# Queries folded 256 at a time, and a value projection with 32 stationary columns and a stage that turns it back

## The chip, the cores and the metric

The kernel runs on one core of one Trainium2 chip. The metric is the device time of one execution in microseconds (us); lower is better. TensorE (PE) multiplies a stationary operand, loaded by a weight load (PEld), with a moving operand that streams through, and writes PSUM banks. VectorE (DVE) and ScalarE (ACT) compute and empty the banks, GpSimd (POOL) issues the gathers, SyncE (SP) issues the other transfers. A matmul on 32-bit floats appears in the trace as two instructions, here called passes; a transpose is one.

## The reference

Sixteen images of 256 channels and 128 x 128 pixels go through a tokenizer, a linear attention layer and a feed-forward layer. Only the tokenizer's sampling attention matters here; the rest is named at the end.

```python
q_feat = bilinear_sample(feature_map, ref[:, :, None, :])[:, :, 0]      # 1024 queries of an image
queries = q_feat @ W_q.T
...                                                                      # 8 sampling points per query, from q_feat
sampled = bilinear_sample(feature_map, sampling_points)                  # [B, 1024, 8, 256]
keys = jnp.einsum('bnpc,dc->bnpd', sampled, W_k)
values = jnp.einsum('bnpc,dc->bnpd', sampled, W_v)
q = queries.reshape(B, Nq, NHEAD, dh)                                    # 8 heads of 32
k = keys.reshape(B, Nq, NHEAD, NHEAD, dh)
v = values.reshape(B, Nq, NHEAD, NHEAD, dh)
scores = jnp.einsum('bnhd,bnphd->bnhp', q, k) / jnp.sqrt(jnp.float32(dh))
attn = jax.nn.softmax(scores, axis=-1)
out = jnp.einsum('bnhp,bnphd->bnhd', attn, v).reshape(B, Nq, C)
...
h = h + attention(layernorm(h)); h = h + ffn(layernorm(h))
```

## The kernel before

The kernel never makes keys or values. It folds W_k into the queries: for each head, the query's 32 features times that head's slice of W_k give a vector of 256 channels (`qk`, L428), which is multiplied with the sampled pixels directly (`scores`, L457). After the softmax the sampled pixels are averaged per head (`weigh`, L469, result `accT`), and only this average goes through W_v (`tokens`, L479).

An image has 1024 queries, 64 groups of 16. One step takes four groups, 64 queries with their 512 samples; an image has 16 steps (k), in four quads of four (kap). The first and last quad are written out, a loop runs over the two between. Two steps make one tile of 128 queries. In a step PE runs, in this order: `qk(k)` into the two work banks; `turn_samples(k)` (transposes of the samples, L447); `turn_probs(k-1)`; `scores(k)`; `weigh(k-1)` into the work banks; `turn_chunk`, which turns one chunk of the next image's pixels (L420); and in even steps `tokens` of the tile that the previous step finished, again in work bank 0. So the two work banks serve folded queries, averages and tokens in turn, and each user waits until the one before has been copied out.

DVE's order in a step is: copies of the folded queries (L965, written with a stride of eight elements), copy of the turned probabilities (L972), the row maximum (L977), interpolation of step k + 1 (three of the four bilinear terms, twelve instructions, L946), normalising, the copy of half the turned pixel chunk (L926), and in even steps the copy of the tokens to `hbuf` (L990). ACT copies the turned samples, takes the exponentials, copies the averages to `accT`, computes the first bilinear term of step k + 1 and copies the other half of the pixel chunk.

SP loads pixel chunks in pairs (`xin`, two buffers), and stores the turned rows. The loads of a pair stand in its queue behind the stores of the pair before, and those wait for the copies by ACT and DVE. Tile by tile, POOL gathers the samples from the stored rows of the image.

`tokens` has the averages of a tile (128 queries, one head, taken out of `accT` with a stride of eight elements) as stationary operand and 32 columns of W_v as moving one; the result has queries on the partitions. After the last step of an image comes `finish`, a list of stages (`END_ORDER`): norm of `hbuf`, transposes, the attention and feed-forward layers of this image, the queries and sampling points of the next one, pixel chunks between them (T), and at the end the store of `hbuf`. The next sample begins on DVE with a wait for that store, because token copies write `hbuf`. The loop over images holds one sample and one `finish`.

## Time and profile before

| what | value |
|---|---|
| median of three runs | 9243.68 us (9231.51 to 9247.53) |
| the profiled execution, its span | 9274.9 us |
| PE busy | 7317.8 us, 79% |
| weight loads busy | 6237.3 us, 67% |
| DVE busy | 4207.9 us, 45% |
| ACT, POOL busy | 2465.1 and 2544.8 us, 27% each |
| granted TensorE clock, mean | 0.775 of full speed |

The span runs from the first to the last instruction of one profiled execution. Busy shares are means over stages with different limits. The chain of work that ended last follows the end back to what released each step of it; a line's share of that chain is time that stood on the path. The granted clock is 1.00 or 0.50 at any moment (2.4 or 1.2 GHz); a value between is the mean of a stretch.

### The profile page before, as it was taken

To read this page: it belongs to the slowest core of one execution; us is meant where nothing else is said; L and a number is where in the kernel's file an instruction comes from. 1 tells how busy PE (TensorE), PEld (TensorE's weight loads), DVE (VectorE), ACT (ScalarE), POOL (GpSimd) and SP (SyncE) were. 2 spreads that over 40 slices of the span, in tenths; PEclk is the share of its full clock that TensorE was granted. 3 is DMA by queue.
4 is the path that set the end of the run, shared out by engine and by line. 5 is a ranking of instruction groups with operands and counts; after the bars stand their busy time and mean duration, and the time that the engine had idled before them with its cause. 6 is when DMAs were issued, how large, how long until landed. Compare 5 with 4: busy or idle time off the path is not lost.

```text
span 9274.9 us, 114653 instructions
## 1 busy us (share of the span) xinstructions
PE 7317.8 (79%) x37248; PEld 6237.3 (67%) x37248; DVE 4207.9 (45%) x9982; ACT 2465.1 (27%) x6352; POOL 2544.8 (27%) x2436
## 2 busy tenths in 40 slices
PE   0488787878878788787878878788787888878888
PEld 0376675857768576675867758576685866758686
DVE  0244444453444444444453444444444454544444
ACT  0223222222222222222222222222222222222222
POOL 0041331413223142331413223132231422314140
PEclk9877778777777777778777787777777777687878
DMA  8554343433434344343433434344343443434130
GB/s 344 190 175 136 115 152 106 154 126 119 149 107 144 112 144 138 116 148 103 161 127 116 148 111 144 114 139 130 120 139 109 157 143 108 142 104 157 48 114 23
DMA packets 619952, 1236.35 MB, mean 133 GB/s; under 512 B 57233, under 2 KB 338257, under 8 KB 617425
## 3 DMA queue, kind: packets, MB, share of 16 engines
q0 software_dynamic: 184320, 604.13, 21.0%
q1 hardware_dynamic: 435152, 626.02, 19.5%
q8 instruction: 278, 4.55, 0.2%
q14 instruction: 202, 1.65, 0.1%
HBM read 877.61 MB, written 352.32 MB: 133 GB/s over the span
## 4 chain that ended last, share of the span: by engine, by line
PE 60%; DVE 17%; issue 7%; ACT 6%; DMA 6%; SPq 2%; another core or an unknown queue 1%; DVEq 1%; ACTq 0%; POOL 0%; POOLq 0%
PE bank L483 11%; PE bank L435 10%; PE bank L466 7%; DMA xin<-in_x 6%; DVE smp L946 6%; PE bank L690 5%; PE bank L697 5%; PE bank L556 5%; PE bank L420 4%; PE bank L447 3%; ACT probs L719 3%; ACT accT L719 2%; DVE smax L977 2%; PE bank L454 1%; PE bank L669 1%
## 5 line engine op out<-in xcount | busy, mean ns | idle before, releaser
L370 POOL DMA_INDIRECT xg<-pixel_rows,idx_now x2048 | 2275.1, 1111 | 3724.9 <-DVE smp L946 3156.1
L435 PE MATMUL bank<-queT,WKP 128*128 128x64 f32 (+1 forms) x8192 | 1406.8, 352 | 265.1 <-ACT accT L719 112.3
L946 DVE SCALAR_TENSOR_TENSOR smp<-xg,wgt,smp 128x256 f32<-128x256 f32 x3072 | 1240.4, 479 | 826.8 <-ACT smp L719 733.4
L435 PEld LDWEIGHTS bank<-queT,WKP 128*128 128x128 f32 x8192 | 1367.7, 265 | 311.1 <-issue 228.9
L420 PE MATMUL bank<-consts,xin 128*128 128x128 f32 x4096 | 711.3, 327 | 925.8 <-DMA xin<-in_x 529.8
L420 PEld LDWEIGHTS bank<-consts,xin 128*128 128x128 f32 x4096 | 572.8, 170 | 1039.3 <-issue 540.1
L483 PE MATMUL bank<-WV,accT 128*128 128x32 f32 x4096 | 997.3, 414 | 45.7 <-ACT accT L719 45.0
L483 PEld LDWEIGHTS bank<-WV,accT 128*128 128x128 f32 x4096 | 984.0, 334 | 66.5 <-ACT accT L719 65.9
L719 ACT ACTIVATE smpT<-bank 128x512 f32<-128x512 f32 x544 | 324.4, 598 | 2535.9 <-PE bank L447 2509.4
L466 PE MATMUL bank<-smpT,qkT 128*128 128x128 f32 x4096 | 874.9, 373 | 0.0
L965 DVE COPY qkT<-bank 128x512 f32<-128x512 f32 x512 | 534.3, 1089 | 684.9 <-PE bank L435 684.9
L466 PEld LDWEIGHTS bank<-smpT,qkT 128*128 128x128 f32 x4096 | 784.6, 268 | 29.9
L719 ACT ACTIVATE probs<-bank,nmax 128x128 f32<-128x128 f32 x1024 | 362.6, 366 | 1380.6 <-DVE nmax L978 1380.6
L926 DVE COPY xrow<-bank 128x512 f32<-128x512 f32 x512 | 351.9, 687 | 724.8 <-PE bank L420 721.5
L370 POOL DMA_INDIRECT xg<-pixel_rows,qidx x256 | 243.2, 950 | 1290.1 <-issue 849.1
L474 PE MATMUL bank<-probs,smp 128*128 128x128 f32 x4096 | 576.3, 301 | 14.0 <-DVE probs L972 14.0
L474 PEld LDWEIGHTS bank<-probs,smp 128*128 128x128 f32 x4096 | 563.0, 220 | 17.4 <-issue 17.4
L447 PE MATMUL bank<-consts,smp 128*128 128x128 f32 x2048 | 423.5, 363 | 156.9 <-DVE smp L946 156.9
L977 DVE TENSOR_REDUCE smax<-bank 128x4 f32<-128x512 f32 x256 | 177.1, 692 | 770.3 <-PE bank L466 770.3
L719 ACT ACTIVATE big<-bank,cols 128x512 f32<-128x512 f32 x384 | 264.8, 702 | 882.9 <-PE bank L690 759.8
L447 PEld LDWEIGHTS bank<-consts,smp 128*128 128x128 f32 x2048 | 348.8, 202 | 187.6 <-DVE smp L946 147.9
L697 PE MATMUL bank<-W,big 128*128 128x256 f32 x2048 | 450.6, 381 | 24.9 <-ACT big L719 24.9
(141 smaller groups left out, 8046.1 us busy)
## 6 DMA issues: line engine op xcount, KB each, us to landing
xin<-in_x SPq DMA_DIRECT2D x512, 512.0 KB, 6.3
pixel_rows<-xrow SPq DMA_DIRECT2D x512, 512.0 KB, 4.4
pixel_rows<-xg SPq DMA_DIRECT2D x16, 4096.0 KB, 75.4
xg<-pixel_rows,idx_now POOLq DMA_INDIRECT x2048, 4.7
out<-hbuf SPq DMA_DIRECT2D x16, 1024.0 KB, 5.9
xg<-pixel_rows,qidx POOLq DMA_INDIRECT x256, 3.7
W<-in_w SPq DMA_DIRECT2D x2, 1024.0 KB, 8.4
WQKV<-in_wqkv SPq DMA_DIRECT2D x1, 768.0 KB, 5.4
```

The costliest lines, as they stand in the source:

```text
L370: nc.gpsimd.indirect_dma_start(out=xg[:, slot, r, :], out_offset=None, in_=pixel_pairs, in_offset=bass.IndirectOffsetOnAxis(ap=index, axis ...
L420: last = tr(rows_bank[r][:, (rr * CH + h) * P:(rr * CH + h + 1) * P], xin[i][:, h, row * W:(row + 1) * W], ident)
L435: last = mm(work_bank[h][:, n * HQ:(n + 1) * HQ], WKP[:, n, h * P:(h + 1) * P], queT[:, n * DH // P, bass.ds(k * HQ, HQ)], start=True, sto ...
L447: last = tr(smpT_bank[pr][:, (g * CH + h) * P:(g * CH + h + 1) * P], smp[:, kap, 2 * pr + g, h * P:(h + 1) * P], ident)
L466: last = mm(o_, qkT[:, hf, h, g * GQ:(g + 1) * GQ, :], smpT[:, hf, g, h, :], start=False, stop=h == CH - 1)
L474: last = mm(work_bank[pr][:, (g * CH + h) * P:(g * CH + h + 1) * P], smp[:, kap, 2 * pr + g, h * P:(h + 1) * P], probs[:, 1, kap % 2, 2 * ...
L483: last = mm(work_bank[0][:, n * DH:(n + 1) * DH], accT[:, h, :, n], WV[:, h, n * DH:(n + 1) * DH], start=h == 0, stop=h == CH - 1)
L556: last = mm(bk[0:m, :], wt[:, h, cc:cc + m], src[:, h, c2 * TC:(c2 + 1) * TC], start=h == 0, stop=h == CH - 1)
L697: last = mm(bk[:, i * C:(i + 1) * C], hid[:, j, (2 * v + i) * P:(2 * v + i + 1) * P], W2[:, j, :], start=j == 0, stop=j == HID // P - 1)
L719: return nc.scalar.activation(o_, i_, f, **kw)
L946: ins = v.scalar_tensor_tensor(dst, xg[:, slot, k // 2, (k % 2) * C:(k % 2 + 1) * C], w(k), dst, ALU.mult, ALU.add)
L965: v.tensor_copy(qkT[:, hf, h, :, :].rearrange("p q n -> p n q"), work_bank[h][:].rearrange("p (n q) -> p n q", n=NH)).then_inc(qk_copied, 1)
```

## The change

Folded queries: `qk` now computes two heads for the 256 queries of a whole quad, so that each 128 x 128 weight meets 256 moving columns instead of 64. Four such calls make a quad's folded queries. The first quad's four calls stand ahead of its first step, each waiting for the copies of the one before; in the steps of the first three quads a call works for the quad after. The result has two buffers of a quad each, in `big`, which the end stages use for their own tensors; its layout is head-major, the copies write runs of 16 elements, and the masks follow the layout. The former buffer's place as scratch (`wk_raw`, `spread`) is taken by `tokT`.

Value projection: `accT` is laid out with queries innermost. `tokens` takes 32 columns of W_v as stationary operand and streams 128 queries; four heads go to four groups of 32 output partitions of the work bank. The result has features on the partitions and goes to `tokT`. A new first stage of `finish`, `tok`, turns it back with 16 transposes into four banks, which DVE and ACT copy to `hbuf` in turn. DVE's wait for the output store moves into that stage. `weigh` waits for the copies that `qk` waited for in its place, and the quads are written out on all engines instead of looped.

```diff
+NQUAD = NHALF // RING
+QQ = RING * HG * GQ
...
-END_ORDER = ("norm1", "T", "xaT", "qin", "T", "qfT", "norm2", "qproj", "T", "xnT", "T", "qkv", "qhidden", "T", "ek",
+END_ORDER = ("tok", "norm1", "T", "xaT", "qin", "T", "qfT", "norm2", "qproj", "T", "xnT", "T", "qkv", "qhidden", "T", "ek",
...
-        qkT = sb("qkT", [P, 2, CH, HQ, NH])
+        tokT = sb("tokT", [P, CH, NQ])
...
-        accT = sb("accT", [P, CH, P, NH])
+        accT = sb("accT", [P, CH, NH, P])
...
+        qkT = big[:].rearrange("p a n -> p (a n)").rearrange("p (u h g n q) -> p u h g n q", u=2, h=CH, g=QQ // GQ, n=NH)
...
-        qfT = accT[:].rearrange("p h q n -> p h (q n)")
-        spread = qkT[:].rearrange("p a h q n -> p a (h q n)").rearrange("p a (t n) -> p a t n", t=NT)
+        qfT = accT[:].rearrange("p h n q -> p h (n q)")
+        spread = tokT[:].rearrange("p a (t n) -> p a t n", t=NT)
...
-            quad(0, first=True, last=False)
-            with engine.Fori(1, NHALF // RING - 1) as u:
-                quad(u, first=False, last=False)
-            quad(NHALF // RING - 1, first=False, last=True)
+            for u in range(NQUAD):
+                quad(u, first=u == 0, last=u == NQUAD - 1)
...
-                def qk(k, kap, u):
-                    if not isinstance(k, int) or k >= 2:
-                        pe.wait_ge(acc_copied, b * (2 * NHALF) + k * 2 - 2)
-                    if kap % 2 == 1:
-                        pe.wait_ge(tok_copied, b * NT + u * 2 + kap // 2)
+                def qk(step, k):
+
+                    if k is None:
+                        if step:
+                            pe.wait_ge(qk_copied, b * (2 * NHALF) + step * 2)
+                    else:
+                        if k >= 2:
+                            pe.wait_ge(acc_copied, b * (2 * NHALF) + k * 2 - 2)
+                        pe.wait_ge(qk_copied, b * (2 * NHALF) + step * 2)
+                        if k % 2 == 1:
+                            pe.wait_ge(tok_copied, b * NT + k // 2)
+                    u, f = step // RING, step % RING
                     for h in range(CH):
-                        for n in range(NH):
-                            last = mm(work_bank[h][:, n * HQ:(n + 1) * HQ], WKP[:, n, h * P:(h + 1) * P],
-                                      queT[:, n * DH // P, bass.ds(k * HQ, HQ)], start=True, stop=True)
+                        for i in range(2):
+                            n = 2 * f + i
+                            last = mm(work_bank[h][:, i * QQ:(i + 1) * QQ], WKP[:, n, h * P:(h + 1) * P],
+                                      queT[:, n * DH // P, u * QQ:(u + 1) * QQ], start=True, stop=True)
                         last.then_inc(qk_done, 1)
...
-                    pe.wait_ge(qk_copied, b * (2 * NHALF) + k * 2 + 2)
+                    pe.wait_ge(qk_copied, b * (2 * NHALF) + (k // RING + 1) * RING * 2)
                     pe.wait_ge(exp_done, b * NHALF + k)
                     for g in range(HG):
                         o_ = score_bank[:, g * P:(g + 1) * P]
                         mm(o_, same_q[:], far_q[:], start=True, stop=False)
                         for h in range(CH):
-                            last = mm(o_, qkT[:, hf, h, g * GQ:(g + 1) * GQ, :], smpT[:, hf, g, h, :], start=False, stop=h == CH - 1)
+                            last = mm(o_, qkT[:, (k // RING) % 2, h, kap * HG + g, :, :].rearrange("p n q -> p (n q)"), smpT[:, hf, g, h, :],
+                                      start=False, stop=h == CH - 1)
...
                 def weigh(k, kap):
                     pe.wait_ge(probT_copied, b * NHALF + k + 1)
+                    pe.wait_ge(qk_copied, b * (2 * NHALF) + min(k + 1 + RING + 1, NHALF) * 2)
+                    if k >= 1:
+                        pe.wait_ge(acc_copied, b * (2 * NHALF) + 2 * k)
+                    if k >= 2 and k % 2 == 0:
+                        pe.wait_ge(tok_copied, b * NT + k // 2)
...
                 def tokens(t):
                     pe.wait_ge(acc_copied, b * (2 * NHALF) + t * 4 + 4)
-                    for n in range(NH):
+                    for a in range(CH):
                         for h in range(CH):
-                            last = mm(work_bank[0][:, n * DH:(n + 1) * DH], accT[:, h, :, n], WV[:, h, n * DH:(n + 1) * DH],
-                                      start=h == 0, stop=h == CH - 1)
+                            for j in range(4):
+                                n = a * 4 + j
+                                last = mm(work_bank[0][j * DH:(j + 1) * DH, a * P:(a + 1) * P], WV[:, h, n * DH:(n + 1) * DH], accT[:, h, n, :],
+                                          start=h == 0, stop=h == CH - 1)
                     last.then_inc(tok_done, 1)
 
                 def quad(u, first, last):
+                    if first:
+                        for step in range(RING):
+                            qk(step, None)
                     for kap in range(RING):
                         k = u * RING + kap
                         have = not (first and kap == 0)
-                        qk(k, kap, u)
+                        if not last:
+                            qk(k + RING, k)
                         turn_samples(k, kap)
...
+                def s_tok():
+                    for v in range(NT // 2):
+                        pe.wait_ge(tok_copied, b * NT + 2 * v + 2)
+                        bk = ring.take(hb_copied, b * 4 + v + 1)
+                        for i in range(2):
+                            for h in range(CH):
+                                last = tr(bk[:, (i * CH + h) * P:(i * CH + h + 1) * P], tokT[:, h, (2 * v + i) * P:(2 * v + i + 1) * P], ident)
+                        last.then_inc(hb_done, 1)
+
                 def s_xaT():
-                    pe.wait_ge(tok_copied, (b + 1) * NT)
+                    ring.copied(hb_copied, b * 4 + 4)
                     turn_tokens(xa, xa_ready, NT, xaT_done, xaT_copied, b)
...
-                            src = work_bank[pr][:].rearrange("p (g h q n) -> p h g (q n)", g=2, h=CH, n=NH)[:, h]
-                            last = fn(accT[:, h, q0:q0 + 2 * GQ, :].rearrange("p (g q) n -> p g (q n)", g=2), src, ACT.Copy)
+                            src = work_bank[pr][:].rearrange("p (g h n q) -> p h n g q", g=2, h=CH, n=NH)[:, h]
+                            last = fn(accT[:, h, :, q0:q0 + 2 * GQ].rearrange("p n (g q) -> p n g q", g=2), src, ACT.Copy)
...
+                def s_tok():
+                    for i in (1, 3):
+                        act.wait_ge(hb_done, b * 4 + i + 1)
+                        act.wait_ge(hb_copied, b * 4 + i)
+                        fn(hbuf[:, 2 * i:2 * i + 2, :].rearrange("p t c -> p (t c)"), banks("hb", i), ACT.Copy).then_inc(hb_copied, 1)
...
-                def copy_qk(k, kap):
-                    hf = kap % 2
-                    if not isinstance(k, int) or k >= 2:
-                        dve.wait_ge(scores_done, b * NHALF + k - 1)
+                def copy_qk(step):
+                    u, f = step // RING, step % RING
+                    if u >= 2:
+                        dve.wait_ge(scores_done, b * NHALF + (u - 1) * RING)
                     for h in range(CH):
-                        dve.wait_ge(qk_done, b * (2 * NHALF) + k * 2 + h + 1)
-                        v.tensor_copy(qkT[:, hf, h, :, :].rearrange("p q n -> p n q"),
-                                      work_bank[h][:].rearrange("p (n q) -> p n q", n=NH)).then_inc(qk_copied, 1)
+                        dve.wait_ge(qk_done, b * (2 * NHALF) + step * 2 + h + 1)
+                        v.tensor_copy(qkT[:, u % 2, h, :, 2 * f:2 * f + 2, :].rearrange("p g n q -> p n g q"),
+                                      work_bank[h][:].rearrange("p (n g q) -> p n g q", n=2, q=GQ)).then_inc(qk_copied, 1)
...
                 def copy_tokens(t):
                     dve.wait_ge(tok_done, b * NT + t + 1)
-                    v.tensor_copy(hbuf[:, t, :], work_bank[0][:, 0:C]).then_inc(tok_copied, 1)
+                    v.tensor_copy(tokT[:, :, t * P:(t + 1) * P], work_bank[0][:, 0:C].rearrange("p (a q) -> p a q", a=CH)).then_inc(tok_copied, 1)
 
                 def quad(u, first, last):
                     if first:
-                        dve.wait_ge(out_stored, b * 16)
+                        for step in range(RING):
+                            copy_qk(step)
                         interp(0, 0, 0)
                         interp(0, 0, 1)
...
-                        copy_qk(k, kap)
+                        if not last:
+                            copy_qk(k + RING)
...
+                def s_tok():
+                    dve.wait_ge(out_stored, b * 16)
+                    for i in (0, 2):
+                        dve.wait_ge(hb_done, b * 4 + i + 1)
+                        if i:
+                            dve.wait_ge(hb_copied, b * 4 + i)
+                        v.tensor_copy(hbuf[:, 2 * i:2 * i + 2, :].rearrange("p t c -> p (t c)"), banks("hb", i)).then_inc(hb_copied, 1)
...
-                run = {"norm1": norm(0, hbuf, xa_ready, lambda: (tok_copied, (b + 1) * NT)),
+                run = {"tok": s_tok, "norm1": norm(0, hbuf, xa_ready, lambda: (hb_copied, b * 4 + 4)),
```

## Rows read from the trace of the kernel before

**Rows 1.** The page: span, and the chain that ended last by line.
```profile
span 9274.9 us, 114653 instructions
...
PE bank L483 11%; PE bank L435 10%; PE bank L466 7%; DMA xin<-in_x 6%; DVE smp L946 6%; PE bank L690 5%; PE bank L697 5%; PE bank L556 5%; PE bank L420 4%; PE bank L447 3%; ACT probs L719 3%; ACT accT L719 2%; DVE smax L977 2%; PE bank L454 1%; PE bank L669 1%
```

**Rows 2.** L977 alone, 2180 to 2470: count, durations, first and last start.
```profile
L977 DVE TENSOR_REDUCE smax<-bank x15: 691/692/692, 2182.9 to 2469.6; 128x4 f32<-128x512 f32 x15
```

**Rows 3.** Timeline of one pair: start us, us, engine, line, operation.
```profile
2264.91 0.69 DVE L977 TENSOR_REDUCE smax<-bank 128x4 f32<-128x512 f32 x1 [1.73 <-PE bank L466]
...
2268.99 4.84 DVE L946 SCALAR_TENSOR_TENSOR smp<-xg,wgt,smp 128x256 f32<-128x256 f32 x12 [3.18 <-ACT smp L719]
...
2274.56 0.68 DVE L926 COPY xrow<-bank 128x512 f32<-128x512 f32 x1
2274.57 0.60 ACT L719 ACTIVATE smpT<-bank 128x512 f32<-128x512 f32 x1 [1.13 <-PE bank L447]
...
2277.38 0.29 PE L464 MATMUL bank<-far_q,same_q 128*128 128x128 bf16 x1 [2.03 <-DVE qkT L965]
...
2281.86 0.69 DVE L977 TENSOR_REDUCE smax<-bank 128x4 f32<-128x512 f32 x1 [4.21 <-PE bank L466]
...
2284.93 1.09 PE L420 MATMUL bank<-consts,xin 128*128 128x128 f32 x8 [0.61 <-DMA xin<-in_x]
...
2293.72 0.42 DVE L990 COPY hbuf<-bank 128x256 f32 x1 [1.52 <-PE bank L483]
...
2294.29 7.08 PE L435 MATMUL bank<-queT,WKP 128*128 x32 [0.72 <-DVE hbuf L990]
...
2306.08 1.95 PE L474 MATMUL bank<-probs,smp 128*128 128x128 f32 x16
2306.28 0.69 DVE L977 TENSOR_REDUCE smax<-bank 128x4 f32<-128x512 f32 x1 [1.59 <-PE bank L466]
```

**Rows 4.** The chain in order of time, 2265 to 2390: start, us, what.
```profile
2276.58 8.23 DMA xin<-in_x
```

**Rows 5.** Windows: stretch, us, busy PE, PEld, DVE, ACT, POOL, clock, DMA.
```profile
2268.60:2272.40 3.80, 3.80 (x34) 3.80 (x35) 3.41 (x9) 1.91 (x5) 0.52 (x1) 1.00 0.00 0
2272.40:2277.30 4.90, 1.72 (x12) 1.01 (x10) 4.87 (x10) 1.19 (x2) 4.16 (x3) 0.91 0.38 84
2277.30:2281.80 4.50, 4.42 (x21) 4.24 (x22) 0.35 (x1) 0.00 (x0) 3.41 (x4) 0.50 0.92 308
...
2285.90:2293.60 7.70, 7.67 (x34) 7.54 (x32) 6.22 (x15) 1.57 (x4) 4.17 (x3) 0.77 0.22 79
2294.30:2301.40 7.10, 7.10 (x34) 7.10 (x35) 1.12 (x1) 0.00 (x0) 4.93 (x6) 0.50 0.87 286
2301.40:2306.30 4.90, 4.90 (x34) 4.55 (x33) 1.81 (x3) 1.20 (x2) 0.00 (x0) 0.77 0.16 52
```

**Rows 6.** Groups by line and shape: count, busy us, mean ns, idle.
```profile
L435 PEld LDWEIGHTS bank<-queT,WKP 128*128 128x128 f32 x8192 | 1367.7, 265 | 311.1 <-issue 228.9 <-ACT accT L719 52.7 <-DVE hbuf L990 27.3
...
L483 PE MATMUL bank<-WV,accT 128*128 128x32 f32 x4096 | 997.3, 414 | 45.7 <-ACT accT L719 45.0
...
L474 PE MATMUL bank<-probs,smp 128*128 128x128 f32 x4096 | 576.3, 301 | 14.0 <-DVE probs L972 14.0
...
L965 DVE COPY qkT<-bank 128x512 f32<-128x512 f32 x512 | 534.3, 1089 | 684.9 <-PE bank L435 684.9
...
L697 PE MATMUL bank<-W,big 128*128 128x256 f32 x2048 | 450.6, 381 | 24.9 <-ACT big L719 24.9
...
L926 DVE COPY xrow<-bank 128x512 f32<-128x512 f32 x512 | 351.9, 687 | 724.8 <-PE bank L420 721.5 <-DVE wsel L1207 3.3
```

**Rows 7.** Timeline at the start of an image's sample.
```profile
2153.27 7.06 PE L435 MATMUL bank<-queT,WKP 128*128 128x64 f32 x32 [5.81 <-issue]
2155.34 4.84 DVE L946 SCALAR_TENSOR_TENSOR smp<-xg,wgt,smp 128x256 f32<-128x256 f32 x12 [6.14 <-DMA out<-hbuf]
```

**Rows 8.** Timeline at the end of an image's sample.
```profile
2477.33 7.82 PE L483 MATMUL bank<-WV,accT 128*128 128x32 f32 x32 [0.75 <-ACT accT L719]
```

17 lines of the change are left out of this document (8 added, 9 removed).

## The prediction

> **What bounds the kernel now.** I read the page first: the span is 9274.9 us, and the chain that ended last runs mostly over PE lines, with L483 (value projection, 11%) and L435 (folded queries, 10%) at its head [rows 1]. These are the two lines that the change rewrites. Shares don't tell what a shorter line gives back, so I then look at the step, the unit that repeats. I call S the instant at which the row maximum (L977) starts, which is when the scores are done. In one image fifteen such starts lie between 2182.9 and 2469.6 [rows 2]: 14 steps, 40.96 us for a pair. The timeline splits a pair: from an odd step's S (2264.91) to the even one's (2281.86) 16.95 us, from there to the next odd one's (2306.28) 24.42 us [rows 3]. A sample has sixteen steps: one first step, seven of the short kind and seven of the long kind.
>
> In the long kind almost everything is one serial chain. The odd step's S releases exponentials, first terms and interpolation (done 8.92 us after S: 2268.99 + 4.84); DVE then copies the turned pixels (from S + 9.65 to S + 10.33) [rows 3]; only then does SP store them and issue the next load, which arrives 8.23 us after its issue at S + 11.67 [rows 4], at S + 19.9. The chunk of the even step waits for it and takes 1.09 us [rows 3]. Behind it on PE stand tokens (7.7 us), the copy, the folded queries (7.1 us at a granted clock of 0.50, against 3.8 us at 1.00 in the other kind of step), and from there 4.9 us to the next S [rows 3, 5]. So both rewritten lines lie on the loop in the long step. In the short step the folded queries run while DVE interpolates; only their two copies are late: the scores start at 2277.38, although the samples were copied at 2275.17 [rows 3].
>
> **Folded queries, steady state.** Now 32 passes a step (8 heads, 2 halves, 2 passes each) of 64 columns, held by a weight load of 167 ns each (1367.7 / 8192) [rows 6]. After: 8 passes of 256 columns. L697 moves 256 columns against a 128-column weight at 450.6 / 2048 = 0.220 us a pass [rows 6]: 8 x 0.22 = 1.8 us. Its windows are dense; scaled by the ratio of the two clock rows, 7.10 / 3.80 = 1.87 [rows 5], the low clock makes it 3.3 us. The queries now belong to step k + 4, so no score waits for this step's copy.
>
> Short step (seven): the scores can start some 0.2 us after the sample copy, 2.0 us earlier than 2277.38. They take 4.4 us at clock 0.50 [rows 5] and 2.4 in the odd step (2303.85 to 2306.28, the L474 row of rows 3 standing right behind them). S to S is then 12.9 to 14.95; I take 14.5, nearer the cold row, because PE's lull before the scores (1.72 busy of 4.90 us [rows 5]) stays. Gain 2.4 each. The first step has the same copy on its path: gain 2.0.
>
> Long step with folded queries (five: steps 3 to 11): odd qk still waits for the token copy, and DVE does that copy behind interpolation, normalising and the pixel copy of the step. This is the new late thing: in the before, tokens ended after all of these (copy at 2293.72, S + 11.86 [rows 3]); now DVE is free for it at S + 10.4, whatever tokens take. Tokens: chunk done at S(odd) + 21.1, which is S(even) + 6.6; 32 passes of 128 columns. The nearest row is L474, 128 columns at 1.95 us for 16 passes at the high clock [rows 3]: 3.9 us; times 1.87, 7.3 us at the low one. No row has 32-column weights beside each other, so below these it may go to a quarter, if four column positions run at once. I take 3.9, since the clock was high when tokens began (0.77 over the block, which fell within it [rows 5]). Tokens end at S + 10.5, qk starts at 11.2 (0.57 from copy start to qk [rows 3]), takes 3.3 cold, then 4.9 to 6.9 (scores cold): 19.4 to 21.4. I take 19.8. Gain 4.6 each.
>
> Why cold: the tokens block was followed by 0.50 [rows 5], and in the new order PE idles before qk. The Trainium skill, TensorE: Matmul & The Clock Gate, section on HAM oscillation, says that idle gaps between bursts send PE back to half clock; this speaks against the change, which makes such a gap. The trace agrees in kind: after the stretch with 1.72 us of work in 4.90 the granted clock was 0.50 [rows 5]. By that rule the scores too would be cold in these five steps, 21.4 instead of 19.8, and the time 16 x 5 x 1.6 = 128 us more.
>
> Long steps of the last quad (two, 13 and 15): no folded queries follow, so nothing waits for the token copy: tokens end at S + 10.5, 0.2 more, 4.9 to S: 15.6; I take 16. Gain 8.4 each.
>
> **Start of a sample.** Now qk runs from 2153.27 while DVE waits 6.14 us for the output store; interpolation ends at 2155.34 + 4.84 = 2160.18, 6.9 us after qk began [rows 7]. After: four folded-query steps, each waiting for the copies of the one before (both work banks are shared), ahead of the interpolation on DVE. A step is 1.8 to 3.3 us plus the last copy, 0.69 (a plain copy, L926) to 1.09 (today's strided one, L965 [rows 6]), plus some 0.3 of hand-over: 2.8 to 4.7. Two cold, two warm with the short copy: 15.0; with 4.84 behind it 19.8, so 12.9 us later than now (9 to 16.7). The store wait moves behind the sample and is covered by it.
>
> **End of a sample.** The last tokens, 7.82 us alone on PE [rows 8], become 3.9: gain 3.9. The new stage adds, between token copy and first norm, four bank copies in turn on DVE and ACT, each waiting for the one before: two of 0.69 and two of 0.60 [rows 3, 6], four hand-overs of 0.2: 3.4; 16 transposes run beside them. Cost 3.5 (3 to 5).
>
> **Covered, taken at nothing.** The two copies (1.4 to 2.2 us) that the short step keeps on DVE: they end before S, since DVE is done with pixels at S + 10.3 and scores at S + 14.5. The added waits of weigh: all were met a step earlier. Accumulator copies on ACT keep 128x256. Gathers: unchanged, far ahead in a 34 us pair. Writing the quads out instead of looping: no row prices it; I take zero.
>
> **Sum** per image: +12.9 - 2.0 - 7 x 2.4 - 5 x 4.6 - 2 x 8.4 - 3.9 + 3.5 = -46.1. Sixteen images: -738 on the span of 9274.9, so 8537. The profiled span lies 31.2 above the median of the three timed runs (9243.68); taking that off, 8505.
>
> **Rivals.**
> Column positions run side by side: tokens take 1.0 (3.9 / 4). The five long steps gain only 0.2 more (DVE's token copy holds them), the last two 2.0 each (interpolation at S + 8.9 holds them, 14.0), the end 2.9: 7.9 more per image, 8380. For: weights of 32 columns go to four separate output quarters. Against: no row shows it. The Trainium skill, TensorEngine Tiling (Array Packing), section Tiling Modes, says that tiles work independently and in parallel; no run here shows it yet.
>
> High clock all through: short steps 12.9, long ones 17.7, start +9, last two 15: -76 per image, 8030. For: passes become longer and denser. Against: PE waits more.
>
> Tokens serial at the low clock (7.3): tokens end at S + 13.9, so the long steps are 22.8 and 19.0, the end gains 0.5: -22 per image, 8900. For: the clock fell within the token block now.
>
> Slower: the narrow passes don't overlap each other. Each then costs its whole duration, between L474's 301 and L483's 414 ns [rows 6]: 9.6 to 13.2 us of tokens. Each us beyond 3.9 costs 5 + 2 + 1 = 8 us per image, so the gain is gone from 9.7 us (0.30 a pass); at 13.2 it is +28 per image, 9695. For: the array changes shape twice per block, and the same page says that a change of tiling mode drains the engine (no row here shows it). Against: everywhere else in the trace passes overlap (L474 141 ns apart at 301 ns long).
>
> It does not do what it says: if the matmuls were not faster with 256 columns; L697's 0.220 speaks against it. With everything at the low clock and serial tokens the sum is about zero, 9240.
>
> **How the numbers follow.** Chances: forecast 0.42, side by side 0.27, high clock 0.08, serial cold tokens 0.12, slower 0.07, no change 0.04. The range takes the first two with the bounds of clock and start, and most of the fourth: 8150 to 8850. Faster by over 0.2% (about what a measurement can tell from no change) 0.89, within it 0.03, slower 0.08.
>
> **What would show it.** Right: folded queries at about 0.22 us a pass; pairs near 34 us; in odd steps DVE's token copy right behind its pixel copy, and PE waiting for it; a burst of 13 to 18 us at an image's start; some 4 us between last token copy and first norm. Wrong: the load of pixels still last before tokens, token blocks above 7 us, gaps between quads, or a granted clock well above or below 0.7 in the sample.

## The result and the profile after

The changed kernel takes 8217.39 us (median of four runs, 8199.04 to 8223.11) against 9243.46 (9231.51 to 9247.53): a ratio of 0.8888, with the interval 0.8875 to 0.8901. It gained 1026 us; the forecast was 738 of gain and 8505 us.

The page of after: the span, two rows of busy time and the chain that ended last, as in [rows 1].

```profile
span 8211.5 us, 99457 instructions
PE 5621.6 (68%) x31360; PEld 4339.5 (53%) x31360; DVE 4042.4 (49%) x10014; ACT 2488.2 (30%) x6384; POOL 2381.2 (29%) x2436
DVE smp L981 11%; PE bank L475 6%; PE bank L719 6%; PE bank L726 5%; PE bank L576 5%; PE bank L444 5%; DMA xin<-in_x 4%; PE bank L421 4%; ACT probs L748 3%; ACT accT L748 2%; POOL xg L371 2%; PE bank L456 2%; ACT smp L748 2%; DMA xg<-pixel_rows,qidx 2%; DVE smax L1012 2%
```

The value projection (now L500), 11% of the chain before, is not among these fifteen; the folded queries (L444) fell from 10% to 5%, and the interpolation on DVE (L981) leads. The groups by line and shape (passes x count, busy us and mean ns of one, idle time before them and what ended it) show what the two lines cost now:

```profile
L444 PE MATMUL bank<-queT,WKP 128*128 128x256 f32 x2048 | 636.3, 464 | 416.6 <-DVE tokT L1025 206.9 <-ACT accT L748 81.6 <-issue 74.3
L1000 DVE COPY big<-bank 128x512 f32<-128x512 f32 x512 | 342.1, 686 | 377.7 <-PE bank L444 377.7
L500 PE MATMUL bank<-accT,WV 128*32 128x128 f32 x4096 | 188.9, 343 | 27.6 <-ACT accT L748 27.6
```

A narrow pass costs 188.9 / 4096 = 0.046 us of PE, where a pass of the old form cost 0.24 [rows 6]. From start to end it takes 343 ns, not much less than the 414 of before [rows 6], so passes lie over each other. Of the idle time before the folded queries, 206.9 us now end with the copy of the tokens, L1025: the wait that the prediction named.

The timeline of one long step of after (start, duration, operation, idle time before it and its releaser), between two starts of the row maximum, L1012, which answers to L977 in [rows 3]:

```profile
2009.88 0.69 DVE L1012 TENSOR_REDUCE smax<-bank 128x4 f32<-128x512 f32 x1 [2.06 <-PE bank L475]
...
2013.84 4.84 DVE L981 SCALAR_TENSOR_TENSOR smp<-xg,wgt,smp 128x256 f32<-128x256 f32 x12 [3.07 <-ACT smp L748]
...
2014.07 1.09 PE L421 MATMUL bank<-consts,xin 128*128 128x128 f32 x8 [2.45 <-DMA xin<-in_x]
...
2015.09 1.67 PE L500 MATMUL bank<-accT,WV 128*32 128x128 f32 x32
...
2019.41 0.68 DVE L961 COPY xrow<-bank 128x512 f32<-128x512 f32 x1
...
2020.01 0.41 DVE L1025 COPY tokT<-bank 128x256 f32<-128x256 f32 x1
...
2020.48 3.78 PE L444 MATMUL bank<-queT,WKP 128*128 128x256 f32 x8 [3.72 <-DVE tokT L1025]
...
2029.01 0.69 DVE L1012 TENSOR_REDUCE smax<-bank 128x4 f32<-128x512 f32 x1 [1.96 <-PE bank L475]
```

Tokens are done at 2016.76 (2015.09 + 1.67). DVE is then in the interpolation until 2018.68, normalises, does its pixel copy, and reaches the token copy at 2020.01; PE stands still for 3.72 us. The clock is low before this wait begins: it fell at 2015.43, inside the token block, soon after the 2.45 us in which PE had waited for the pixel load. The same stretch in windows (length; busy time of PE, PEld, DVE, ACT, POOL; granted clock, DMA share, GB/s): tokens, wait, folded queries, scores.

```profile
2015.00:2016.80 1.80, 1.76 (x34) 1.21 (x32) 1.80 (x6) 0.48 (x1) 0.09 (x1) 0.62 0.69 272
2016.80:2020.40 3.60, 0.00 (x0) 0.00 (x0) 3.57 (x9) 0.00 (x0) 2.99 (x3) 0.50 0.33 100
2020.40:2024.10 3.70, 3.62 (x9) 2.80 (x10) 0.71 (x2) 0.00 (x0) 2.79 (x4) 0.50 0.86 257
2024.10:2029.00 4.90, 4.65 (x35) 4.38 (x34) 1.38 (x2) 1.20 (x2) 2.49 (x4) 0.84 0.85 270
```

Where the time came from, as means in us over the fifteen images that have a following one. Steps are measured between starts of the row maximum (S). The start of a sample runs from the feed-forward layer's last addition of its bias to the first S, and the end from the last S to the first norm statistics. The finish lies between these two, and its mean is over the fourteen images whose finish is of full length.

| per image | before | after | gain | forecast gain |
|---|---|---|---|---|
| start of the sample | 19.3 | 27.1 | -7.8 | -12.9 |
| first step | 15.5 | 13.5 | 2.0 | 2.0 |
| seven short steps, each | 16.6 | 13.9 | 2.7 | 2.4 |
| five long steps, each | 24.5 | 18.4 | 6.1 | 4.6 |
| last two long steps, each | 24.5 | 13.8 | 10.7 | 8.4 |
| end of the sample | 16.6 | 12.1 | 4.5 | 0.4 |
| finish | 219.4 | 221.3 | -1.9 | 0 |
| sum | 558.6 | 491.4 | 67.2 | 46.1 |

Sixteen times 67.2 is 1075, beside 1063 between the two profiled spans.

### The profile page after: what moved, and what is told of

It is laid out like the page before. It is cut to its first block, busy times and chain, and to the rows that moved or that the text cites. A ratio compares the mean times of both kernels' runs of the same rounds, so it can differ in the third digit from the quotient of the medians.

```text
span 8211.5 us, 99457 instructions
## 1 busy us (share of the span) xinstructions
PE 5621.6 (68%) x31360; PEld 4339.5 (53%) x31360; DVE 4042.4 (49%) x10014; ACT 2488.2 (30%) x6384; POOL 2381.2 (29%) x2436
## 4 chain that ended last, share of the span: by engine, by line
PE 46%; DVE 22%; issue 12%; ACT 9%; DMA 6%; POOL 2%; SPq 1%; another core or an unknown queue 1%; DVEq 0%; ACTq 0%; POOLq 0%
DVE smp L981 11%; PE bank L475 6%; PE bank L719 6%; PE bank L726 5%; PE bank L576 5%; PE bank L444 5%; DMA xin<-in_x 4%; PE bank L421 4%; ACT probs L748 3%; ACT accT L748 2%; POOL xg L371 2%; PE bank L456 2%; ACT smp L748 2%; DMA xg<-pixel_rows,qidx 2%; DVE smax L1012 2%
## 5 line engine op out<-in xcount | busy, mean ns | idle before, releaser
L371 POOL DMA_INDIRECT xg<-pixel_rows,idx_now x2048 | 2105.5, 1028 | 3230.7 <-DVE smp L981 2665.2
L981 DVE SCALAR_TENSOR_TENSOR smp<-xg,wgt,smp 128x256 f32<-128x256 f32 x3072 | 1238.6, 478 | 718.5 <-ACT smp L748 718.5
L444 PE MATMUL bank<-queT,WKP 128*128 128x256 f32 x2048 | 636.3, 464 | 416.6 <-DVE tokT L1025 206.9
L475 PE MATMUL bank<-smpT,big 128*128 128x128 f32 x4096 | 763.8, 339 | 0.0
L444 PEld LDWEIGHTS bank<-queT,WKP 128*128 128x128 f32 x2048 | 447.8, 230 | 567.7 <-DVE tokT L1025 188.0
L475 PEld LDWEIGHTS bank<-smpT,big 128*128 128x128 f32 x4096 | 692.8, 239 | 25.6
L1000 DVE COPY big<-bank 128x512 f32<-128x512 f32 x512 | 342.1, 686 | 377.7 <-PE bank L444 377.7
L489 PE MATMUL bank<-probs,smp 128*128 128x128 f32 x4096 | 502.6, 276 | 12.5 <-DVE probs L1007 12.5
L489 PEld LDWEIGHTS bank<-probs,smp 128*128 128x128 f32 x4096 | 480.0, 193 | 16.3 <-DVE probs L1007 16.3
L719 PE MATMUL bank<-big,W 128*128 128x512 f32 x1024 | 464.7, 613 | 0.0
L748 ACT ACTIVATE xrow<-bank 128x512 f32<-128x512 f32 x512 | 311.7, 609 | 485.3 <-PE bank L421 484.9
```

The source lines that it names most:

```text
L371: nc.gpsimd.indirect_dma_start(out=xg[:, slot, r, :], out_offset=None, in_=pixel_pairs, in_offset=bass.IndirectOffsetOnAxis(ap=index, axis ...
L444: last = mm(work_bank[h][:, i * QQ:(i + 1) * QQ], WKP[:, n, h * P:(h + 1) * P], queT[:, n * DH // P, u * QQ:(u + 1) * QQ], start=True, sto ...
L475: last = mm(o_, qkT[:, (k // RING) % 2, h, kap * HG + g, :, :].rearrange("p n q -> p (n q)"), smpT[:, hf, g, h, :], start=False, stop=h == ...
L489: last = mm(work_bank[pr][:, (g * CH + h) * P:(g * CH + h + 1) * P], smp[:, kap, 2 * pr + g, h * P:(h + 1) * P], probs[:, 1, kap % 2, 2 * ...
L719: last = mm(bk[:], W1[:, h, j * P:(j + 1) * P], xaT[:, h, c2 * TC:(c2 + 1) * TC], start=h == 0, stop=h == CH - 1)
L748: return nc.scalar.activation(o_, i_, f, **kw)
```

## The experiments

My theory at this point: the long step is held by the token copy on DVE behind interpolation and pixel copy, and by the low clock that the wait leaves behind; the column positions run side by side; the rest of the gain is the fold. All ratios below are to the kernel before.

**Each half alone.** Without the swap (folding kept; queries stationary again but contiguous, tokens straight to `hbuf`, no `tok` stage):

```diff
...
-                                last = mm(work_bank[0][j * DH:(j + 1) * DH, a * P:(a + 1) * P], WV[:, h, n * DH:(n + 1) * DH], accT[:, h, n, :],
...
+                            last = mm(work_bank[0][:, n * DH:(n + 1) * DH], accT[:, h, n, :], WV[:, h, n * DH:(n + 1) * DH],
...
-                    v.tensor_copy(tokT[:, :, t * P:(t + 1) * P], work_bank[0][:, 0:C].rearrange("p (a q) -> p a q", a=CH)).then_inc(tok_copied, 1)
...
+                    v.tensor_copy(hbuf[:, t, :], work_bank[0][:, 0:C]).then_inc(tok_copied, 1)
...
```

> The changed kernel with the operand swap undone: tokens has the queries as stationary operand again (now without a stride, since the averages keep their new layout) and 32 columns of W_v as moving one, the result goes straight to hbuf, and the turn-back stage is gone. Folded queries stay at 256. Theory (the stride made the old block 7.7 us; without it a block takes about 4; the token copy and the stage bound what the swap can give): long steps +0.9, last two long ones +2, end -0.9 per image, about 8217 + 122 = 8340. Rival (the block is slow because its moving operand is narrow): it stays near 7.7 us, long steps +4, about 8600.

Without the fold (swap kept, 64 queries a pass and a step's own queries again; the copies of the folded queries keep their short form):

```diff
...
-                                      queT[:, n * DH // P, u * QQ:(u + 1) * QQ], start=True, stop=True)
+                                      queT[:, n * DH // P, k * HQ:(k + 1) * HQ], start=True, stop=True)
...
```

> The changed kernel with the folding undone: 64 queries per weight load, within each step, as before (the copies keep their short form, the swap and the turn-back stage stay). Theory (the value projection alone gains little in the long steps, because the folded queries then wait for the token copy behind interpolation and still take 7.1 us cold): short steps 16, long ones about 23, total about 8950. Rival (the gains of the two parts add, and tokens' 6.2 us come off every long step): about 8450.

Measured: 8543.74 without the swap (0.9232, 0.9214 to 0.9249), 8835.21 without the fold (0.9551, 0.9533 to 0.957). Fold alone gains some 710 us, swap alone some 420, both 1026; the parts overlap by about 100. The overlap doesn't lie in the five long steps: there the fold alone gains 2.9 us a step, the swap alone 1.8, and both together 6.1, more than their sum. It lies in the short steps (2.5 and 1.5, together 2.7; the run without the fold keeps the shorter copies) and at the end of the sample (4.3 and 4.5, together 4.5). The run without the swap came 200 us over what I expected, nearer to the rival's 8600; the run without the fold came 115 below. A long step without the swap, from its timeline:

```profile
2083.89 6.87 PE L498 MATMUL bank<-WV,accT 128*128 128x32 f32 x32
...
2090.80 0.42 DVE L1025 COPY hbuf<-bank 128x256 f32<-128x256 f32 x1 [5.18 <-PE bank L498]
...
2091.28 3.65 PE L444 MATMUL bank<-queT,WKP 128*128 128x256 f32 x8 [0.52 <-DVE hbuf L1025]
```

I had taken the contiguous 32-column block at its high-clock price. Over the run it takes 3.66 to 6.88 us, where the strided block of before took 7.6 to 7.8: starts of passes lie 0.115 us apart at the high clock and 0.215 at the low one. Of the 128 blocks 10 ran at the high clock throughout and 48, as the one shown, at the low one; in 70 the clock fell within the block, PE at work since it had stood idle ahead of it. The folded queries behind start low in all 75 long steps. Making the weight load contiguous is thus only part of what the swap gives. Without the fold the low clock stands over all or part of the folded queries in 74 of 75 long steps (6.8 us in the mean for 32 passes), and the token copy is what most of their idle time waits for:

```profile
L436 PE MATMUL bank<-queT,WKP 128*128 128x64 f32 x8192 | 1378.4, 347 | 662.5 <-DVE tokT L1012 476.5 <-ACT accT L735 106.6 <-issue 75.8
```

**One column position.** All heads write the same 32 output partitions, so no two passes have column positions of their own. The values of three heads in four are left out of the result; the number of passes is the same, in another order:

```diff
...
-                        for h in range(CH):
-                            for j in range(4):
+                        for j in range(4):
+                            for h in range(CH):
...
-                                last = mm(work_bank[0][j * DH:(j + 1) * DH, a * P:(a + 1) * P], WV[:, h, n * DH:(n + 1) * DH], accT[:, h, n, :],
+                                last = mm(work_bank[0][0:DH, a * P:(a + 1) * P], WV[:, h, n * DH:(n + 1) * DH], accT[:, h, n, :],
...
```

> The changed kernel with all four heads of a tokens block sent to the same 32 output partitions instead of four groups (the other partitions keep what stood there, so the value projection of three heads in four is left out of the result; the number of passes, their columns and weights are the same). Theory (the block takes 1.5 us because four column positions run at once): a block goes to 3.5 us or more, about 0.11 a pass, last two long steps and the end +2 each, about 8340. Rival (a pass with 32 stationary columns is cheap by itself): 1.5 us, 8217 within 0.3%.

Measured: 8218.71 (0.8882, 0.8866 to 0.8898), the time of the change itself; I had expected 120 more. The group of its passes, and a long step:

```profile
L500 PE MATMUL bank<-accT,WV 128*32 128x128 f32 x4096 | 571.6, 308 | 28.7 <-ACT accT L748 28.5
```

```profile
2006.51 4.71 PE L500 MATMUL bank<-accT,WV 128*32 128x128 f32 x32
...
2011.25 0.43 DVE L1025 COPY tokT<-bank 128x256 f32<-128x256 f32 x1 [1.34 <-PE bank L500]
...
2011.73 1.99 PE L444 MATMUL bank<-queT,WKP 128*128 128x256 f32 x8 [0.52 <-DVE tokT L1025]
```

Side by side is real: 571.6 / 188.9 = 3.0 times in PE time, 0.140 against 0.046 us a pass. These are means over both clocks; at the high clock a block takes 3.68 us here and 1.08 in after, 3.4 times. In the sampling steps it is worth next to nothing: from the first S to the last, 231.7 us an image here and 230.7 in after. The block, 4.9 us in the mean of the five long steps, fills what was a wait; the folded queries start 1.8 us later (S + 12.6 against 10.8), but because PE worked until then they run at the high clock (1.99; 70 of 75 below 2.2), and the long step is 18.7 beside 18.4. In the last two long steps, where I had expected 2 us more, the mean is 13.8 as in after (14.9 and 12.6, against 13.8 and 13.9): the longer block is paid for by the scores, whose last 4 us before S run at a clock of 1.00, against 0.84 and 0.69 in after. The end of the sample is 2.6 longer (I had expected 2), the start 1.5. With 1.0 in the steps, these 5.1 us an image come back in the finish (216.2 instead of 221.3), a place that this edit doesn't touch. There the two kernels differ in when the clock comes up. Two windows each (27 to 37 and 37 to 45 us behind the first norm statistics) in after, of a long finish (223.2) and of a short one (216.6):

```profile
2254.06:2264.06 10.00, 9.14 (x44) 8.75 (x42) 8.94 (x30) 0.21 (x1) 0.00 (x0) 0.50 0.53 176
2264.06:2272.06 8.00, 8.00 (x16) 3.63 (x16) 3.79 (x7) 1.76 (x3) 0.00 (x0) 0.75 0.00 0
2759.18:2769.18 10.00, 9.14 (x53) 7.55 (x52) 8.97 (x30) 0.59 (x2) 0.00 (x0) 0.81 0.61 203
2769.18:2777.18 8.00, 7.67 (x38) 4.62 (x37) 5.66 (x11) 3.51 (x7) 0.00 (x0) 1.00 0.05 17
```

In the first window the clock is at 0.50 in the long finish and at 0.81 in the short one, with PE busy for 9.14 us in both. Short finishes (below 217.5) are 4 of 14 in after and 12 of 14 here. Two windows of one run can't show what sets that moment, so the cause stays open, and the equal total is no proof that the positions are worth nothing. For the sampling steps, their own times show it.

**Does the token copy hold the long step?** Tokens go to the bank of the turned probabilities, so the folded queries no longer wait for their copy; the next turning of probabilities does:

```diff
...
-                        if k % 2 == 1:
-                            pe.wait_ge(tok_copied, b * NT + k // 2)
...
+                    if k >= 2 and k % 2 == 0:
+                        pe.wait_ge(tok_copied, b * NT + k // 2)
...
-                                last = mm(work_bank[0][j * DH:(j + 1) * DH, a * P:(a + 1) * P], WV[:, h, n * DH:(n + 1) * DH], accT[:, h, n, :],
+                                last = mm(probT_bank[j * DH:(j + 1) * DH, a * P:(a + 1) * P], WV[:, h, n * DH:(n + 1) * DH], accT[:, h, n, :],
...
```

> The changed kernel, but tokens writes the bank of the turned probabilities instead of work bank 0, so that the next step's folded queries no longer wait for the token copy (the turning of probabilities waits for it instead). Theory (the token copy, queued on VectorE behind interpolation, holds the five long steps): folded queries start right after tokens, the 3.7 us wait is gone, long steps 18.4 -> about 16.3 us, total 8217 - 5 x 16 x 2.1 = about 8050. Rival (the pixel load or the low clock holds these steps): the wait is replaced by another of the same length, 8217 within 0.3%.

Measured: 8002.78 (0.8658, 0.8636 to 0.868), some 50 below what I expected. Its long step:

```profile
2056.98 1.94 PE L498 MATMUL bank<-accT,WV 128*32 128x128 f32 x32
...
2058.84 2.19 PE L442 MATMUL bank<-queT,WKP 128*128 128x256 f32 x8
...
2060.99 0.41 DVE L1023 COPY tokT<-bank 128x256 f32<-128x256 f32 x1
```

The folded queries start behind the tokens without a wait, ahead of the copy, and take 2.3 us in the mean; the five long steps fall from 18.4 to 15.0. That the copy held them is shown. The last two long steps rise from 13.8 to 15.7: there the turning of the probabilities now waits for the copy.

**Is it the low clock?** Three matmuls of 512 columns (six passes) into the idle work bank, between tokens and folded queries:

```diff
...
+                            if not last:
+                                for _ in range(3):
+                                    mm(work_bank[1][:], WQKV[:, 0, 0:P], WQKV[:, 0, 0:TC], start=True, stop=True)
...
```

> The changed kernel with three extra matmuls of 512 columns behind each tokens block of the first three quads, written to a work bank that is free and overwritten next: TensorE is busy during the wait for the token copy. Nothing of the result changes. Theory (the wait drops the clock, and the folded queries behind it take 3.8 us at 0.50 instead of 2.0): long steps 18.4 -> about 17.1, total about 8115. Rival (the clock falls for what lies before, or the extra work delays the folded queries): 8217 or more.

Measured: 8186.8 (0.8847, 0.8816 to 0.8878). In a long step:

```profile
2036.82 1.83 PE L500 MATMUL bank<-accT,WV 128*32 128x128 f32 x32
2038.58 2.84 PE L526 MATMUL bank<-WQKV 128*128 128x512 f32 x6
2039.38 0.41 DVE L1028 COPY tokT<-bank 128x256 f32<-128x256 f32 x1
2041.26 1.89 PE L444 MATMUL bank<-queT,WKP 128*128 128x256 f32 x8
```

The folded queries take 1.9 us in 74 of 75 long steps, where 46 of 75 were near 3.8 in after: with PE at work instead of idle, the clock is up when they begin. But the wait for the copy isn't always what lowered it. In 30 of those 46 steps of after the clock was low already when the tokens ended, as in the step shown, and the wait only kept it there; in 16 it fell during the wait. With the filler it was low at the end of the tokens in 43 of 75 steps, and rose while the filler ran. The total came 70 us over what I expected: the filler also delays the folded queries (their start goes from S + 10.8 to S + 11.5), so only 0.9 a step is left, and the start of the sample gives 1.9 back.

**Does the pixel load hold the long step?** The load of a buffer goes behind the store of the same buffer in SP's queue instead of behind both stores:

```diff
...
+                    if after is not None:
+                        load(*after, i)
...
```

> The changed kernel with another order of SyncE's queue: each chunk's load stands right behind the store of the same buffer's chunk, so the first chunk of a pair no longer waits for the second store of the pair before. Theory (in the five long steps the token copy is last, not the pixel load): tokens begin earlier (S + 6.7 -> about 4.5), the wait for the token copy grows by as much (2.4 -> 4.5 us), folded queries still start at S + 10.8 and the long steps stay at 18.4 within 0.3; what the end stages save on their own chunks, some 3 us per image, gives about 8170. Rival (the load is still the last thing in these steps): long steps about 16.5, total about 8040.

Measured: 8257.88 (0.8921, 0.8892 to 0.8951), 40 us slower than the change, though the first image's first S comes 44 us sooner; I had expected 8170. Its long step:

```profile
1979.32 0.69 DVE L1016 TENSOR_REDUCE smax<-bank 128x4 f32<-128x512 f32 x1 [2.21 <-PE bank L479]
...
1982.91 1.08 PE L504 MATMUL bank<-accT,WV 128*32 128x128 f32 x32 [0.96 <-ACT accT L752]
...
1989.46 0.41 DVE L1029 COPY tokT<-bank 128x256 f32<-128x256 f32 x1
1989.92 3.78 PE L448 MATMUL bank<-queT,WKP 128*128 128x256 f32 x8 [5.94 <-DVE tokT L1029]
...
1998.54 0.69 DVE L1016 TENSOR_REDUCE smax<-bank 128x4 f32<-128x512 f32 x1 [1.95 <-PE bank L479]
```

Tokens begin 3.1 us sooner (S + 3.6 instead of 6.7), and all of it turns into waiting: 5.9 us, with the folded queries at S + 10.6 as before, now nearly always at the low clock throughout (3.8 us in 73 of 75). Here it is the wait for the copy that lowers the clock: in all 75 steps it is at 1.00 until the tokens end and at 0.50 when the folded queries begin. The long step is 19.1. So the load is not last in the changed kernel; the copy is.

**The start of the sample.** DVE interpolates between its copies of the first quad's four calls, instead of behind all of them, and the first call for the second quad goes behind the first step's scores on PE:

```diff
...
+                        if not have:
+                            qk(k + RING, k)
...
-                        for step in range(RING):
-                            copy_qk(step)
+                        copy_qk(0)
+                        copy_qk(1)
...
```

> The changed kernel with another order at the start of a sample: VectorE interpolates between the copies of the four folded-query calls, and the call for the second quad stands behind the first step's scores. Theory (the start is a serial chain: burst of 12.5 us, then 4.8 us of interpolation): interpolation goes into the hand-over gaps, 3.5 us less per image, 8217 - 56 = about 8160. Rival (what the start saves is given back in the first step, because the gathers or ScalarE are late): 8217 within 0.2%.

Measured: 8097.34 (0.8751, 0.8722 to 0.8779): the start falls from 27.1 to 22.3 and the first step from 13.5 to 11.6, in all 6.7 us, where I had expected 3.5. Together with the own bank:

> Both edits at once: tokens in the bank of the turned probabilities, and interpolation between the copies at the start. The theories of the two say that they touch different stretches and add: about 8050 - 56 = 7990. Rival (they share a limit): no better than the better one alone.

7892.34 (0.8538, 0.8517 to 0.856). The two gains, 215 and 120 us, add up nearly in full: 325 of 335.

**Own bank only where it pays.** As the last run, but the last quad keeps the work bank for its tokens:

```diff
...
+                    tb = probT_bank if t < (NHALF - RING) // 2 - 1 else work_bank[0]
...
```

> Tokens in the bank of the turned probabilities in the first three quads only, in the last quad in work bank 0 as in the changed kernel, and interpolation between the copies at the start. Theory (where no folded queries follow, the own bank only makes the turning of probabilities wait: 13.85 -> 15.3 in the two last long steps): these go back to 13.85, 2 x 16 x 1.5 = 48 us less than the 7892 of both edits, about 7845. Rival: the slower last steps come from elsewhere, 7892 within 0.2%.

7861.38 (0.8483, 0.8459 to 0.8507); the last two long steps are back at 13.9. With the early load besides:

> The kernel with the bank by quad and the interleaved start, and the loads of the pixel chunks moved forward in SyncE's queue as well. Theory (with the token copy out of the way the pixel load is last in the long steps): long steps 15.1 -> about 14, end stages some 3 us less per image, about 7845 - 16 x (5 x 1.1 + 3) = 7710. Rival (VectorE's own order bounds both kinds of step at about 14 to 15 already): 7800.

7757.42 (0.8382, 0.8362 to 0.8403), the best of all, 460 us below the changed kernel. Its long step:

```profile
1884.27 1.08 PE L505 MATMUL bank<-accT,WV 128*32 128x128 f32 x32 [0.96 <-ACT accT L755]
1885.28 2.00 PE L446 MATMUL bank<-queT,WKP 128*128 128x256 f32 x8
...
1890.82 0.41 DVE L1033 COPY tokT<-bank 128x256 f32<-128x256 f32 x1
```

The same early load that cost 40 us gives 104 here; in both, 44 us sooner at the first image's first S are counted in. With the copy off the path the load is last, and the long step falls from 15.2 to 14.0. Tokens begin 3.1 us sooner (S + 3.6 instead of 6.7), so of these 1.2 reach the step. I had expected 7710 in all, and 7800 if VectorE's own order bounds the step; the time lies between.

**Writing the quads out.** The kernel before with its loop over the two inner quads written out:

```diff
...
-            with engine.Fori(1, NHALF // RING - 1) as u:
-                quad(u, first=False, last=False)
...
+            for u in range(NHALF // RING):
+                quad(u, first=u == 0, last=u == NHALF // RING - 1)
```

> The kernel before with the four quads of a sample written out instead of looped, and nothing else. Theory (the loop's turns cost nothing on the path): 9243 within 0.2%. Rival (each turn of the loop stalls an engine by 1 to 2 us): three turns per image, 50 to 90 us less; or, with more code to fetch, more.

9216.51 (0.9954, 0.9935 to 0.9972). I had taken zero; it is 42 us less than the 9258 of the runs of before beside it. Of 4.3 us per image in its profile 1.1 lie between the first and the last S, 0.5 in the end, and 2.7 in the finish, which this edit doesn't touch: 11 of 14 finishes are short here, 4 of 14 in before. How writing out the loop shifts the moment at which the clock comes up there, stays open.

## Why the prediction was right, and where its terms were off

**Right in mechanism, low in size.** The measured 8217 lies 288 us under the forecast and 67 over the lower bound: nearly all terms that missed were too pessimistic. The folded queries became short passes, the token copy behind DVE's interpolation, normalising and pixel copy became the new late thing in five of seven long steps, and PE waits for it. The places in time agree: tokens begin at S + 6.7 (forecast 6.6), folded queries at S + 10.8 (11.2). That these take 3.2 us in the mean (3.3) is luck: the forecast is for the low clock throughout, and the mean is made of 46 steps near 3.8, 20 near 2.0 and 9 between. A pass of the folded queries takes 0.25 us at the high clock (1.99 / 8) and 0.31 in the mean (636.3 / 2048), where the prediction had 0.22. The first step and the short steps gave 2.0 and 2.7 (2.0 and 2.4). The stage that turns tokens back shows as forecast, bank copies in turn on DVE and ACT, 2.9 us from the end of the token copy to the norm (3.5); the end of a sample in after:

```profile
2222.74 1.08 PE L500 MATMUL bank<-accT,WV 128*32 128x128 f32 x32 [0.75 <-ACT accT L748]
...
2223.88 0.42 DVE L1025 COPY tokT<-bank 128x256 f32<-128x256 f32 x1 [4.00 <-PE bank L500]
2224.44 0.69 DVE L1088 COPY hbuf<-bank 128x512 f32<-128x512 f32 x1
...
2225.17 0.60 ACT L748 ACTIVATE hbuf<-bank 128x512 f32<-128x512 f32 x1 [2.48 <-DVE hbuf L1088]
2225.80 0.69 DVE L1088 COPY hbuf<-bank 128x512 f32<-128x512 f32 x1 [0.67 <-ACT hbuf L748]
2226.52 0.60 ACT L748 ACTIVATE hbuf<-bank 128x512 f32<-128x512 f32 x1 [0.76 <-DVE hbuf L1088]
2227.15 2.71 DVE L1067 BATCH_NORM_STATS2 stats<-hbuf 128x6 f32<-128x256 f32 x8 [0.66 <-ACT hbuf L748]
```

**The tokens' term, 3.9.** It was taken from the nearest row, 128-column weights one behind the other. The row itself was fair for passes in turn at the high clock: 3.7 us with one column position, and 4.5 in the mean of all blocks. But the positions run side by side, 1.1 us at the high clock and 1.7 in the mean of the long steps. That was the rival at 8380. Its near zero for the five long steps came out, as the one-position run shows from the other side. At the end it gave 2.9 more than the forecast, and 4.1 were measured: 2.8 by the tokens (7.82 us before, 1.08 now), 0.6 because they begin sooner behind the last S (7.7 us instead of 8.3), and 0.7 because the stage adds 2.8 us and not 3.5. For the last two long steps its number came out (14.0, measured 13.8), but not its reason: with the positions in turn they take 13.8 as well. So the rival is borne out in the cost of a pass and at the end, and most of the distance from 8505 to 8217 is not its doing. The Trainium skill, TensorEngine Tiling (Array Packing), section Tiling Modes, says that tiles work in parallel, and the trace agrees, with 3.0 times less PE time. The drain on a change of mode that the same section names isn't visible: the 32 passes take 1.08 us with a change on either side, and in the own-bank run the folded queries start behind them without a gap.

**The start's term, 12.9.** I priced two of the four calls at the low clock. The start of a sample in after shows one, as in thirteen of the sixteen images (in two none is, in one three are):

```profile
1961.22 3.45 PE L444 MATMUL bank<-queT,WKP 128*128 128x256 f32 x8 [5.82 <-issue]
...
1965.45 1.99 PE L444 MATMUL bank<-queT,WKP 128*128 128x256 f32 x8 [0.78 <-DVE big L1000]
...
1968.23 1.99 PE L444 MATMUL bank<-queT,WKP 128*128 128x256 f32 x8 [0.79 <-DVE big L1000]
...
1971.01 1.99 PE L444 MATMUL bank<-queT,WKP 128*128 128x256 f32 x8 [0.78 <-DVE big L1000]
...
1973.65 4.83 DVE L981 SCALAR_TENSOR_TENSOR smp<-xg,wgt,smp 128x256 f32<-128x256 f32 x12
...
1982.39 0.69 DVE L1012 TENSOR_REDUCE smax<-bank 128x4 f32<-128x512 f32 x1 [2.71 <-PE bank L475]
```

The clock came up within the first, and the copies are 0.69, so three calls run every 2.8 us: a burst of 12.5 us, not 15.0, and the scores behind it meet a higher clock. The cost was 7.8, below my bounds of 9 to 16.7.

**The five long steps' term, 4.6.** Folded queries to the next S took 4.5 us instead of 4.9 to 6.9: the scores behind cold folded queries ran at a mean clock of 0.84 in the window above, not at the low one. The steps with cold folded queries take 19.2, those with warm ones 16.8. The oscillation that the Trainium skill describes (TensorE: Matmul & The Clock Gate, HAM oscillation) is there: clock 0.50 through the wait and the folded queries behind it. It just doesn't reach as far as the 21.4 of its variant in the prediction; cold steps are 2.4 us longer than warm ones.

**Taken at nothing.** The finish grew by 1.9 us an image. As many finishes are short as before (4 of 14), but all are longer by 1 to 2. In the chain of after the gathers of the query features appear (2% on POOL, 2% on the DMA), which I had left out; that they are the cause was not tried. Writing out the quads, also taken at zero, brought some 40 us in the kernel before; what it brings in the changed one was not measured.

Per image the misses are 5.1 (start), 7.3 (five long steps), 4.6 (last two), 2.0 (short) and 4.1 (end), less 1.9 (finish): 21.2 on a forecast of 46.1. By what the runs show, side by side positions give 2.6 of them at the end and 1.0 in the steps; in the start and in the scores of the long steps the rows show a higher clock than the forecast took. One of the prediction's own signs of being wrong is there: the granted clock between the first and the last S of an image, which it put near 0.7, rose from 0.74 to 0.83. That is part of the way to its rival of a high clock all through (8030). The load of the pixels is also still last before the tokens (2.45 us of waiting in the step shown), which it named as another sign, though its own sum has the tokens wait for it.

## What to carry to other kernels

Shortening one operation on a chain is worth what the next one in line allows: a token block of 1.7 or of 4.9 us gives long steps of nearly the same length, since its result waits in another engine's queue, and idle time is paid a second time at the clock. Look first for the wait that a shared buffer makes between engines: a bank of their own for the tokens gave 215 us, where tripling their speed gave the sampling steps 1 us an image, 16 in all. An earlier load paid only after that (104 us gained, where it had cost 40). Where narrow passes can go to different output partitions, price them side by side.

## What the runs showed of the hardware

- Four column positions together cost 0.046 us for a pass of 128 columns and 32 weight columns, in turn 0.140; at the high clock 32 passes take 1.08 and 3.68 us.
- A wait on TensorE can cost twice: its own length, and the work behind it at half the clock (folded queries 3.78 against 1.99 us). A wait of 5.9 us took the clock from 1.00 to 0.50 in 75 of 75 steps of the early-load run. With work in the wait, even without use, the clock was up behind it in 74 of 75.
- The clock can fall while PE is at work, behind an idle stretch: it did within 70 of the 128 token blocks of the kernel without the swap, where a pass goes from 0.115 to 0.215 us. The 48 such blocks that began at the low clock, 6.9 us long, ended at it. Of the one-position blocks 68 began at the low clock, and all 128 ended at the high one.
- A copy of 128x512 from PSUM that writes runs of sixteen elements takes 686 ns, as a plain one (687), where the stride of eight elements took 1089 [rows 6].
